# A graph network with a mixture of experts on one core: the tiles' up-projection in plain float32, and its units with two pairs of PSUM banks

## Chip, cores and metric

The kernel runs on one NeuronCore of a Trainium2 chip. Five engines work side by side, each with its own queue, in order: TensorE (PE: matmuls and transposes), VectorE (DVE), ScalarE (ACT), GpSimd (POOL) and SyncE (SP, which issues most transfers). They meet by semaphores. Results of PE land in PSUM, eight banks of 128 partitions by 512 float32; everything else is in SBUF. The metric is device time in microseconds (us) of one execution.

## The reference, cut to what matters

```python
B, N, D = 8, 1024, 128            # 8 graphs of 1024 nodes, 128 features
x = x + gnn(layernorm(x), adj)    # 3 layers: m = h @ weight[i]; a = A^T m; h = GRU(a, h)
y = layernorm(x)
gate = y @ Wg + bg                # 8 experts, the best two of them for every node
_, idx = top_k(gate, 2)
mask = one_hot(idx, 8).sum(-2)
h = gelu(einsum('td,edh->teh', y, W1) + b1)      # up-projection, D=128 -> H=256
out = einsum('teh,ehd->ted', h, W2) + b2         # down-projection, 256 -> 128
x = x + einsum('ted,te->td', out, mask)          # all of it in float32
```

## The kernel before, in words

Graphs 0 to 7 pass one after the other through the three layers (`graph(b)`, on every engine). There PE works in float32r: a float32 value is split into a high and a low part, and a product is made of three matmuls (high x high, high x low, low x high).

The experts are worked off sparsely for graphs 0 to 6. Each node's row is scattered by POOL (`scatter`, indirect transfers) into a list in HBM that is sorted by expert, and a table on the chip (`tab_e`, `tab_x`) says of each half tile (256 rows) to which expert it belongs and where it starts. The 36 tiles of 512 rows run in two stretches: tiles 0 to 23 (graphs 0 to 4) between graphs 6 and 7, and tiles 24 to 35 (graphs 5 and 6) after graph 7. Graph 7 itself, the last, is worked off densely at the end: 16 *units*, each one expert on one half (512 nodes) of the graph, with the sum weighted by the selection.

A tile's way, written as software pipeline `step(s, n)` on each engine:

- SP (L443 on) loads two row numbers from `tab_x` into registers and issues the transfers of tile n+4 into `xg`; it stores tile n-1's result `yo` into `sorted_y`.
- PE (L1332 on) transposes tile n+2 into a bank `XT`, makes the up-projection of tile n+1 into the banks `U` (per half and per 128 hidden features three float32r matmuls of 256 columns: 12 per tile), and the down-projection of tile n in plain float32 (8 matmuls of 128 columns, with the weights `w2_all` as the moving side, chosen by a register).
- ACT (L736 on) copies tile n+2 out of `XT` as its high part `xT_hi`, and makes the GELU of tile n+1 with a bias from `b1_all`, chosen by two registers.
- DVE (L1070 on) adds b2 to tile n-1's result (`yo`), subtracts `XT - xT_hi` into `xT_lo` for tile n+2, and copies the two experts' weights, high and low part (512 columns each), out of `w1_all` into the slot `w1[k]` of tile n+2. Then come the *extras* of the step: the routing of graphs 5, 6 or 7 (residual, norm, gates, places, tables), the conversion of the last adjacency matrix, sums of finished graphs (`totals`). Two register loads from `tab_e` for tile n+3 close the step. `w1` has two slots, `XT` and `U` two banks each.

W1 comes by one transfer into `stage`; DVE splits it once (`split_first`, L971, in graph 6) into `w1_all`. After the sums for tiles, POOL gathers the tiles' results back (`gather`, 16 indirect transfers per graph, in this order of its queue: graphs 0, 1, 2, a quarter of 3, then `scale(LAST)`, which the last graph's norm needs, then the rest). `totals` on DVE add them to x, graph by graph; those of graphs 4, 5 and 6 stand behind units 0, 8 and 13.

A unit (`unit_up`, `unit_down` on PE, `unit` on ACT and DVE) is: six float32r matmuls of 512 columns into the pair of banks `U`, two GELUs on ACT, eight plain float32 matmuls of 128 columns into a bank `Y`, four weighted adds on DVE. PE's order is down(u), up(u+1):

```python
            for u in range(len(UNITS)):
                unit_down(u)
                if u == 0:
                    for c2 in range(2):
                        bias_rows(c2)
                if u + 1 < len(UNITS):
                    unit_up(u + 1)
```

## Time and profile before

| what | value |
|---|---|
| three runs | 718.81, 711.28, 720.14 us; median 718.81 |
| the profiled execution | 714.26 us, of which the span from the first to the last instruction is 712.5 us |
| PE busy | 650.5 us, 91% |
| DVE, ACT, POOL busy | 510.5, 334.4, 338.9 us: 72%, 47%, 48% |
| the chain of work that ended last | PE 65%, DVE 13%, ACT 7%, POOL 4%, DMA 4% |
| mean granted TensorE clock | 0.980 |

The span has these parts: graphs 0 to 6 until about 409 us, the first stretch of tiles from 415.7 to 518.5, graph 7 until 570.5, the second stretch until 635.4, and the units until the end. A row of the timeline reads: start, length, engine, line of the kernel, operation, out <- in, shapes, count, and in brackets the time the engine stood idle before it and who released it. Records of matmuls overlap, since each includes its way through the array; the distance from one start to the next is what a matmul costs in a row of them. `ag_hi`, `ag_lo`, `hN_hi`, `hN_lo` are, in the tiles' stretches, the places of `xT_hi`, `xT_lo` and the two slots of `w1`; `A` there holds `w1_all`, and `rt` and `zt` are the GELU's outputs.

### The profile page before, as it was taken

How to read it: one execution, taken by the hardware profiler on the slowest of the kernel's cores; microseconds unless marked ns; L12 is line 12 of the kernel's file. 1: busy time of each engine (PE TensorE's matmuls, PEld its weight loads, DVE VectorE, ACT ScalarE, POOL GpSimd, SP SyncE). 2: the span in 40 equal slices, each digit the busy share in tenths (PEclk: the TensorE clock that was granted, in tenths of full speed). 3: DMA queues.
4: the chain of work that ended last, by engine and by line, in shares of the span. 5: the costliest groups of instructions: out<-in, count | busy, mean ns of one | idle time of the engine just before them, and what ended most of it. 6: DMA issues, size and time to landing. Idle time of an engine off the chain costs nothing.

```text
span 712.5 us, 12321 instructions
## 1 busy us (share of the span) xinstructions
PE 650.5 (91%) x3689; PEld 549.3 (77%) x3689; DVE 510.5 (72%) x1199; ACT 334.4 (47%) x633; POOL 338.9 (48%) x336
## 2 busy tenths in 40 slices
PE   2899999999999999999999979898899988888786
PEld 1678788778778878878877769898887777877665
DVE  3567787997898898898788788767636767554233
ACT  2145437437437536635733765654433353732322
POOL 2112322256546636636637704601717757777720
PEclk9999999999999999999999999999999989998999
DMA  8411912212411511511342265753522256642221
GB/s 280 166 60 54 297 53 92 96 53 91 153 46 52 196 41 49 200 45 49 107 124 68 67 237 160 241 153 122 161 78 53 73 148 172 175 140 79 57 63 44
DMA packets 58622, 81.89 MB, mean 115 GB/s; under 512 B 9136, under 2 KB 44606, under 8 KB 58558
## 3 DMA queue, kind: packets, MB, share of 16 engines
q1 hardware_dynamic: 47952, 64.77, 28.0%
q0 software_dynamic: 7168, 14.69, 7.0%
q10 hardware_dynamic: 3438, 1.65, 0.9%
q8 instruction: 31, 0.51, 0.3%
q14 instruction: 33, 0.27, 0.1%
HBM read 57.76 MB, written 23.33 MB: 114 GB/s over the span
## 4 chain that ended last, share of the span: by engine, by line
PE 65%; DVE 13%; ACT 7%; POOL 4%; issue 4%; DMA 4%; DVEq 1%; ACTq 1%; SPq 0%; POOLq 0%
PE banks L1252 22%; PE banks L1245 17%; PE banks L1378 7%; PE banks L1423 5%; PE banks L1355 5%; PE banks L1209 3%; POOL got L603 3%; DMA x<-in_x_dram 2%; PE banks L1413 2%; PE banks L1228 2%; ACT rt L778 1%; ACT zt L778 1%; PE banks L1340 1%; DVEq L995 1%; ACT rt L714 1%
## 5 line engine op out<-in xcount | busy, mean ns | idle before, releaser
L584 POOL DMA_INDIRECT sorted_x<-xr,rows_now x112 | 114.5, 1023 | 90.0 <-DVEq L902 58.5
L1245 PE MATMUL banks<-A,hN_hi 128*128 128x512 f32 x384 | 153.6, 400 | 0.2
L1245 PE MATMUL banks<-A,hN_lo 128*128 128x512 f32 x384 | 150.3, 391 | 0.0
L603 POOL DMA_INDIRECT got<-sorted_y,slots x112 | 110.6, 987 | 53.3 <-issue 47.6
L571 POOL TENSOR_TENSOR zh<-zt,hT 128x512 f32<-128x512 f32 x42 | 55.1, 1312 | 168.7 <-ACT zt L716 168.6
L1245 PEld LDWEIGHTS banks<-A,hN_hi 128*128 128x128 f32 x384 | 72.3, 188 | 17.4 <-DVE hN_lo L963 2.8
L1245 PEld LDWEIGHTS banks<-A,hN_lo 128*128 128x128 f32 x384 | 72.4, 188 | 14.4
L702 ACT ACTIVATE ag_hi<-banks 128x512 fp32r<-128x512 f32 x48 | 28.6, 596 | 116.1 <-PE banks L1245 116.1
L1007 DVE TENSOR_TENSOR ag_lo<-banks,ag_hi 128x512 fp32r<-128x512 f32 x48 | 32.5, 688 | 43.8 <-ACT ag_hi L702 43.2
L1252 PE MATMUL banks<-hT_hi,wh_hi 128*128 128x512 f32 x144 | 60.0, 416 | 3.6 <-DVE hT_lo L828 2.4
L1252 PE MATMUL banks<-ag_hi,wi_hi 128*128 128x512 f32 x144 | 59.0, 410 | 2.6 <-DVE ag_lo L1007 2.6
L822 DVE TENSOR_SCALAR A<-stage 128x1024 fp32r<-128x1024 int32 x64 | 59.0, 952 | 0.0
L714 ACT ACTIVATE rt<-banks,brz 128x512 f32<-128x512 f32 x48 | 33.2, 691 | 54.6 <-PE banks L1252 53.8
L1252 PE MATMUL banks<-hT_hi,wh_lo 128*128 128x512 f32 x144 | 57.7, 400 | 0.0
L1252 PE MATMUL banks<-hT_lo,wh_hi 128*128 128x512 f32 x144 | 57.5, 399 | 0.0
L1252 PE MATMUL banks<-ag_hi,wi_lo 128*128 128x512 f32 x144 | 57.1, 397 | 0.0
L1252 PE MATMUL banks<-ag_lo,wi_hi 128*128 128x512 f32 x144 | 56.9, 395 | 0.0
L1083 DVE TENSOR_TENSOR yo<-banks,b_all 128x256 f32<-128x256 f32 x72 | 27.1, 418 | 33.3 <-PE banks L1378 22.7
L1150 DVE SCALAR_TENSOR_TENSOR x<-banks,sel,x 128x128 f32<-128x128 f32 x64 | 18.0, 344 | 40.9 <-PE banks L1423 40.9
L724 ACT ACTIVATE rt<-rt,bcol 128x512 f32<-128x512 f32 x48 | 34.9, 726 | 23.9 <-DVE rt L1021 23.8
L1355 PE MATMUL banks<-ag_hi,hN_lo 128*128 128x256 f32 x144 | 33.9, 317 | 8.4 <-DVE hN_lo L1096 8.4
L1039 DVE SCALAR_TENSOR_TENSOR rt<-zt,rt 128x512 f32<-128x512 f32 x48 | 33.1, 690 | 9.8 <-ACT rt L724 9.8
(191 smaller groups left out, 1440.0 us busy)
## 6 DMA issues: line engine op xcount, KB each, us to landing
stage<-in_adj_dram SPq DMA_DIRECT2D x64, 512.0 KB, 4.4
xg<-sorted_x SPq DMA_DIRECT2D x72, 128.0 KB
sorted_y<-yo SPq DMA_DIRECT2D x36, 256.0 KB
out_dram<-x SPq DMA_DIRECT2D x7, 512.0 KB
sorted_x<-zeros SPq DMA_DIRECT2D x18, 128.0 KB
sorted_x<-xr,rows_now POOLq DMA_INDIRECT x112
got<-sorted_y,slots POOLq DMA_INDIRECT x112
x<-in_x_dram ACTq DMA_DIRECT2D x2, 512.0 KB, 7.7
```

Of the source, the lines that this page charges most:

```text
L571: nc.gpsimd.tensor_tensor(zh[c][:, :], zt[c][:, :], hidden(l, hT)[:, c, :], ALU.mult).then_inc(zh_done, 1)
L584: nc.gpsimd.indirect_dma_start(out=sorted_x[round_of(b)], out_offset=bass.IndirectOffsetOnAxis(ap=rows_now[:, t, k:k + 1].bitcast(U32), ax ...
L603: nc.gpsimd.indirect_dma_start(out=got[:, q % 2, t, j, :], out_offset=None, in_=sorted_y[r], in_offset=bass.IndirectOffsetOnAxis(ap=y_rows ...
L714: nc.scalar.activation(rt[c][:, :], R, ACT.Sigmoid, bias=brz[:, 0:1]).then_inc(r_done, 1)
L724: nc.scalar.activation(rt[c][:, :], rt[c][:, :], ACT.Tanh, bias=bcol[:, 2:3]).then_inc(n_done, 1)
L822: nc.vector.tensor_scalar(A[b % 2 if b < LAST else 0][:, t, :], stage[:, t % STG, :], 0, None, ALU.not_equal).then_inc(a_made, 1)
L1039: nc.vector.scalar_tensor_tensor(out=rt[c][:, :], in0=zt[c][:, :], scalar=1.0, in1=rt[c][:, :], op0=ALU.subtract, op1=ALU.mult).then_inc(v ...
L1245: ins = nc.tensor.matmul(AG[c], h[:, t, :], A[b % 2 if b < LAST else 0][:, t, CH * c:CH * c + CH], start=(t == 0 and h is hidden(l, hN_hi) ...
L1252: ins = nc.tensor.matmul(dst, w, r, start=(start and i == 0), stop=(stop and i == 2))
L1355: ins = nc.tensor.matmul(U[c][:, part(h, SUB)], w, v[j][:, part(h, SUB)], start=(i3 == 0), stop=(i3 == 2))
L1378: ins = nc.tensor.matmul(y_bank(s, m)[:, t, :], g[k][c][:, P * t:P * t + P], w2_all[:, bass.ds(e[t // ST], 1), c, :].rearrange("p o d -> p ...
L1423: ins = nc.tensor.matmul(Y[k][:, t, :], gd[k][c][:, P * t:P * t + P], w2_all[:, e, c, :], start=(c == 0), stop=(c == HC - 1))
```

## The change

1. The tiles' up-projection is one plain float32 matmul for each half and each 128 hidden features (4 per tile instead of 12). `xT` is one copy by ACT; DVE's subtraction is gone.
2. W1 lies whole in `w1_raw`, in the space of the odd graphs' adjacency matrix, with the bias in two more columns per expert (`RW` = 258). DVE copies 258 columns per half into the slot instead of 512. The GELU takes its bias from the slot, so DVE's copy also waits for the GELU two tiles before. ACT loads no registers.
3. One instruction loads both registers of a tile, on SP, DVE and PE, without the check of bounds behind it.
4. The units keep float32r; the split of W1 for them is made in eight pieces, one per expert, in the second stretch of tiles, after graph 7 is done with its adjacency matrix.
5. The units alternate between two pairs of banks (3 and 6; 1 and 4). up(0) is issued ahead of the last tile's down, up(1) behind it, and then down(u), up(u+2).
6. W1 and the bias (now two transfers) start behind graph 5's last aggregation rather than behind the conversion for graph 6. The tables lie in the odd adjacency matrix's space, too. The last matrix's transfers no longer wait for the split.

```diff
-        SELT, BIAS = [bank(0), bank(7)], [bank(3).rearrange("p (t d) -> p t d", t=CT), bank(6).rearrange("p (t d) -> p t d", t=CT)]
+        SELT, BIAS = [bank(0), bank(7)], [bank(i).rearrange("p (t d) -> p t d", t=CT) for i in (0, 7)]
+        UD = [[bank(3), bank(6)], U]
...
+        RW = HC * P + HC
+        w1_raw = mem.over("w1_raw", [P, E, RW], F32, "A1")
...
@@ block.sync
-            sp.wait_ge(a_made, 8 * LAST)
-            sp.dma_start(w1_raw, W1.rearrange("e d h -> d e h")).then_inc(w1_in, 16)
             sp.wait_ge(ag_full, 6 * (LAST - 1))
+            sp.dma_start(w1_raw[:, :, 0:HC * P], W1.rearrange("e d h -> d e h")).then_inc(w1_in, 16)
+            for c in range(HC):
+                sp.dma_start(w1_raw[:, :, HC * P + c], b1[:, P * c:P * c + P].rearrange("e j -> j e"), allow_slow_non_contiguous=True).then_inc(w1_in, 16)
             sp.dma_start(w2_all[:, :, :, :], W2.rearrange("e (c h) d -> h e c d", h=P)).then_inc(w2_in, 16)
-            sp.dma_start(b1_all[:, :], b1.rearrange("e (c j) -> j (e c)", j=P), allow_slow_non_contiguous=True).then_inc(b1_in, 16)
...
@@ block.scalar, step and the end
-                    nc.scalar.activation(xT_hi[turned_at(s, m)][:, :], XT[turned_at(s, m)], ACT.Copy).then_inc(x_hi, 1)
+                    nc.scalar.activation(xT[turned_at(s, m)], XT[turned_at(s, m)], ACT.Copy).then_inc(x_turned, 1)
...
-                    e = [nc.values_load(of(tab_e, PARTS * m + h), engines=[ENGINE.Activation], min_val=0, max_val=E - 1) for h in range(PARTS)]
...
-                            ins = nc.scalar.activation(g[p][c][:, part(h, SUB)], U[c][:, part(h, SUB)], ACT.Gelu, bias=bias[h][:, 0, c:c + 1])
+                            ins = nc.scalar.activation(g[p][c][:, part(h, SUB)], U[c][:, part(h, SUB)], ACT.Gelu, bias=w1[p][:, h, HC * P + c:HC * P + c + 1])
...
+            unit(0)
             for c2 in range(2):
...
-            for u in range(len(UNITS)):
+            for u in range(1, len(UNITS)):
                 unit(u)
...
@@ block.vector
-            def split_first():
-                dve.wait_ge(w1_in, 16)
-                dve.wait_ge(ag_full, 6 * (LAST - 1))
...
+            def split_first(e):
+                dve.wait_ge(ag_full, 6 * B)
+                nc.vector.tensor_copy(w1_all[:, e, 0:HC * P], w1_raw[:, e, 0:HC * P]).then_inc(w_high, 1)
+                dve.wait_ge(w_high, e + 1)
+                nc.vector.tensor_tensor(w1_all[:, e, HC * P:2 * HC * P], w1_raw[:, e, 0:HC * P], f32(w1_all[:, e, 0:HC * P]), ALU.subtract).then_inc(w_low, 1)
...
-                return [nc.values_load(of(tab_e, PARTS * m + h), engines=[ENGINE.DVE], min_val=0, max_val=E - 1) for h in range(PARTS)]
+                return nc.values_load_multi_w_load_instructions(
+                    tab_e[0:1, PARTS * m:PARTS * m + PARTS], engines=[ENGINE.DVE], min_val=0, max_val=E - 1,
...
-                        if l == 2 and c == 0 and b == LAST - 1:
-                            split_first()
...
-                    dve.wait_ge(x_hi, m + 1)
-                    j = turned_at(s, m)
-                    nc.vector.tensor_tensor(xT_lo[j][:, :], XT[j], f32(xT_hi[j][:, :]), ALU.subtract).then_inc(x_lo, 1)
+                    if m == 0:
+                        dve.wait_ge(w1_in, 16 + 16 * HC)
                     need(dve, u_full, 2 * m - 2)
+                    need(dve, g_made, 2 * m - 2)
                     dve.sem_inc(passed_by["dve"], 1)
                     for h in range(PARTS):
-                        e = expert[m][h]
-                        ins = nc.vector.tensor_copy(w1[k][:, h, :], f32(w1_all[:, bass.ds(e, 1), :].rearrange("p o c -> p (o c)")))
+                        ins = nc.vector.tensor_copy(w1[k][:, h, :], w1_raw[:, bass.ds(expert[m][h], 1), :].rearrange("p o c -> p (o c)"))
...
+                if s == 1 and 0 <= i < E:
+                    split_first(i)
...
@@ block.tensor
+            def unit_up(u):
+                k = u % 2
+                c2, e = UNITS[u]
+                for c in range(HC):
+                    need(pe, d_gelu, HC * (u - 2) + c + 1)
...
+                        ins = nc.tensor.matmul(UD[k][c], w, v[:, c2, :], start=(j == 0), stop=(j == 2))
+                    ins.then_inc(d_up, 1)
...
-                            hi, lo = w1[p][:, h, P * c:P * c + P], w1[p][:, h, HC * P + P * c:HC * P + P * c + P]
-                            for i3, (w, v) in enumerate(((hi, xT_hi), (hi, xT_lo), (lo, xT_hi))):
-                                ins = nc.tensor.matmul(U[c][:, part(h, SUB)], w, v[j][:, part(h, SUB)], start=(i3 == 0), stop=(i3 == 2))
+                            ins = nc.tensor.matmul(U[c][:, part(h, SUB)], w1[p][:, h, P * c:P * c + P], xT[j][:, part(h, SUB)],
+                                                   start=True, stop=True)
...
+                if s == 1 and m == M - 1:
+
+                    pe.wait_ge(x_turned, M)
+                    pe.wait_ge(w_low, E)
+                    pe.wait_ge(late_lo, 2)
+                    unit_up(0)
...
             pe.wait_ge(g_made, 2 * M)
-            unit_up(0)
+            unit_up(1)
...
             for u in range(len(UNITS)):
+                if u == 1:
+                    pe.wait_ge(yo_made, M)
                 unit_down(u)
...
-                if u + 1 < len(UNITS):
-                    unit_up(u + 1)
+                if u + 2 < len(UNITS):
+                    unit_up(u + 2)
```

On DVE, in a step of the first stretch, this stands between one step's extras and the next before the change (`ISA` are register instructions; `ag_lo` is `xT_lo`, `hN_lo` a slot of `w1`, `A` the split weights):

```order
L995 TENSOR_LOAD tab_e
L995 ISA x2
L995 TENSOR_LOAD tab_e
L995 ISA x2
L1083 ISA
L1083 TENSOR_TENSOR yo_135<-banks,b_all 128x256
L1083 ISA
L1083 TENSOR_TENSOR yo_135<-banks,b_all 128x256
L1091 TENSOR_TENSOR ag_lo_71<-banks,ag_hi_69 128x512
L1096 ISA
L1096 COPY hN_lo_67<-A_57 128x512
```

With the change the same place on DVE reads (`w_1` is a slot of `w1`, `w_raw` the whole weights):

```order
L996 TENSOR_LOAD tab_e
L1084 ISA
L1084 TENSOR_TENSOR yo_136<-banks,b_all 128x256
L1084 ISA
L1084 TENSOR_TENSOR yo_136<-banks,b_all 128x256
L1096 ISA
L1096 COPY w_1_131<-w_raw 128x258
L1096 ISA
L1096 COPY w_1_131<-w_raw 128x258
```

One load with its checks and the subtraction have gone, and the copies are 258 columns wide.

On PE, at the seam of the last tile and the units, before the change (L1378 is the last tile's down, L1413 up(0), L1397 the selection's transposes, L1423 down(0)):

```order
L1378 MATMUL banks<-w_all,zt_75 128x128
L1378 MATMUL banks<-w_all,zt_74 128x128
L1378 MATMUL banks<-w_all,zt_75 128x128
L1413 MATMUL banks<-hT_hi_60,A_57 128x512
L1413 MATMUL banks<-hT_lo_62,A_57 128x512
L1413 MATMUL banks<-hT_hi_60,A_57 128x512 x2
L1413 MATMUL banks<-hT_lo_62,A_57 128x512
L1413 MATMUL banks<-hT_hi_60,A_57 128x512
L1397 MATMUL banks<-ident_bf,sel_bf 8x128 x8
L1423 MATMUL banks<-w_all,rt_72 128x128
```

With the change PE has, from the second last tile's down (L1397 now) to the last tile's, up(0) in L1338:

```order
L1397 MATMUL banks<-w_all,rt_71 128x128
L1397 MATMUL banks<-w_all,rt_72 128x128
L1338 MATMUL banks<-hT_hi_59,A_55 128x512
L1338 MATMUL banks<-hT_lo_61,A_55 128x512
L1338 MATMUL banks<-hT_hi_59,A_55 128x512 x2
L1338 MATMUL banks<-hT_lo_61,A_55 128x512
L1338 MATMUL banks<-hT_hi_59,A_55 128x512
L1385 TENSOR_LOAD tab_e
L1397 ISA
L1397 MATMUL banks<-w_all,zt_73 128x128
```

up(0) has moved one tile's down ahead; behind that down the same five rows stand once more, as up(1), ahead of the selection's transposes.

## Rows read from the trace of the kernel before

**Rows 1.** Table by stretches: stretch, length, busy us (count) per engine, PEclk, DMA, GB/s

```profile
415.70:518.50 102.80, 95.59 (x793) 92.70 (x794) 73.76 (x205) 56.34 (x132) 34.99 (x34) 0.97 0.56 179
...
570.50:610.30 39.80, 30.97 (x222) 29.06 (x220) 26.44 (x68) 21.20 (x49) 26.79 (x27) 0.87 0.56 162
610.30:635.40 25.10, 24.58 (x198) 23.18 (x198) 18.80 (x42) 12.44 (x29) 19.31 (x20) 1.00 0.57 165
635.40:651.50 16.10, 12.45 (x69) 10.32 (x68) 6.11 (x14) 4.89 (x8) 12.14 (x14) 0.79 0.26 73
651.50:706.40 54.90, 44.79 (x286) 36.85 (x286) 19.42 (x60) 17.19 (x27) 23.44 (x25) 1.00 0.20 55
```

**Rows 2.** Timeline of PE, one undisturbed tile of the first stretch

```profile
464.04 0.60 PE L1340 MATMUL banks<-ident,xg 128*128 128x128 f32 x4
...
464.60 0.28 PE L1355 MATMUL banks<-ag_lo,hN_hi 128*128 128x256 f32 x1
...
465.92 1.95 PE L1378 MATMUL banks<-w_all,zt 128*128 x16
467.70 0.60 PE L1340 MATMUL banks<-ident,xg 128*128 128x128 f32 x4
```

**Rows 3.** Timeline of all engines, a norm on DVE and PE behind it

```profile
442.19 1.63 DVE L803 BATCH_NORM_STATS2 r_st<-x 128x6 f32<-128x128 f32 x8
...
446.75 0.68 DVE L1091 TENSOR_TENSOR ag_lo<-banks,ag_hi 128x512 fp32r<-128x512 f32 x1
...
447.35 0.76 DVE L1096 CAST hN_hi<-A 128x512 fp32r x2
...
448.16 0.39 PE L1355 MATMUL banks<-ag_hi,hN_hi 128*128 128x256 f32 x1 [1.75 <-DVE hN_hi L1096]
```

**Rows 4.** Timeline, second stretch: POOL's scale, ACT behind it, PE; POOL's last gather

```profile
603.15 1.68 POOL L575 TENSOR_TENSOR r_rstd<-r_veps,mhalf 128x8 f32<-128x8 f32 x1
...
605.14 3.19 ACT L655 ACTIVATE xr<-x,r_shift,r_rstd 128x128 f32<-128x128 f32 x8 [2.15 <-POOL r_shift L577]
...
610.32 0.39 PE L1355 MATMUL banks<-ag_hi,hN_lo 128*128 128x256 f32 x1 [2.23 <-DVE hN_lo L1096]
...
681.23 1.03 POOL L603 DMA_INDIRECT got<-sorted_y,slots  x1 [0.30 <-issue]
```

**Rows 5.** Timeline of PE and ACT, one unit of the tail

```profile
651.57 2.05 PE L1423 MATMUL banks<-w_all,rt 128*128 128x128 f32 x16 [0.78 <-ACT rt L778]
...
653.69 0.40 PE L1413 MATMUL banks<-hT_lo,A 128*128 128x512 f32 x1
...
654.42 1.32 ACT L778 ACTIVATE zt<-banks,b_all 128x512 f32<-128x512 f32 x2 [2.90 <-PE banks L1413]
...
654.62 0.39 PE L1413 MATMUL banks<-hT_hi,A 128*128 128x512 f32 x1
...
655.79 2.05 PE L1423 MATMUL banks<-w_all,zt 128*128 128x128 f32 x16 [0.78 <-ACT zt L778]
```

**Rows 6.** One line's instructions: DVE's register loads (ns min/median/max, first and last start)

```profile
L995 DVEq TENSOR_LOAD <-tab_e x72: 297/304/887, 406.2 to 625.0; - x72
L995 DVEq FUSED_REGOPS  x72: 190/190/197, 406.7 to 625.3; - x72
```

**Rows 7.** One line's instructions: SP's issue of the bias transfer

```profile
L486 SPq DMA_DIRECT2D b_all<-in_L_ffn_b_dram x1: 4152/4152/4152, 354.6 to 354.6; - x1
```

**Rows 8.** Timeline: the end of the split on DVE, the first up on PE

```profile
410.15 2.29 DVE L976 TENSOR_TENSOR A<-w_raw,A 128x2048 fp32r<-128x2048 f32 x1
...
415.75 0.39 PE L1355 MATMUL banks<-ag_hi,hN_hi 128*128 128x256 f32 x1 [2.69 <-DVE hN_hi L1096]
```

**Rows 9.** Timeline of PE: the first unit's down

```profile
638.22 2.02 PE L1423 MATMUL banks<-w_all,rt 128*128 128x128 f32 x16 [2.16 <-ACT rt L778]
```

**Rows 10.** DMA issues: the last graph's stores, KB each, us to landing

```profile
out_dram<-x SPq DMA_DIRECT2D x2, 256.0 KB, 2.3
```

**Rows 11.** One line's instructions: the down-projection's weight loads (ns)

```profile
L1378 PEld LDWEIGHTS banks<-w_all,rt x288: 186/192/333, 420.7 to 631.5; 128*128 128x128 f32 x144
```

More of the change, by code:

```diff
@@ L238, in gnn_ffn @@
         yo = [mem.over(f"yo{i}", [P, CT, P], F32, f"zh{i}") for i in range(2)]
-        xT_hi, xT_lo = ag_hi, ag_lo
+        xT = [mem.over(f"xT{i}", [P, CH], F32, f"ag_hi{i}")[:, :] for i in range(2)]
         most_rows = max(ROUND_GRAPHS) * W
@@ L443, in pad, with rows_of @@
                              zeros[:, :, :].to_broadcast([P, ST, P])).then_inc(padded, 16)
+            def rows_of(m):
+                return nc.values_load_multi_w_load_instructions(
+                    tab_x[0:1, PARTS * m:PARTS * m + PARTS], engines=[ENGINE.SP], min_val=0, max_val=SPARE,
+                    skip_runtime_bounds_check_because="the table is clamped to its range where it is made")[1]
             def step(s, n):
@@ L451, in step @@
                     sp.sem_inc(passed_by["sp"], 1)
-                    row = [nc.values_load(of(tab_x, PARTS * m + h), engines=[ENGINE.SP], min_val=0, max_val=SPARE) for h in range(PARTS)]
+                    row = rows_of(m)
                     if m == FIRST_TILE[r]:
@@ L744, in step @@
                     p = m % 2
-                    e = [nc.values_load(of(tab_e, PARTS * m + h), engines=[ENGINE.Activation], min_val=0, max_val=E - 1) for h in range(PARTS)]
-                    act.sem_inc(passed_by["act"], 1)
-                    bias = [b1_all[:, :].rearrange("p (e c) -> p e c", e=E)[:, bass.ds(e[h], 1), :] for h in range(PARTS)]
                     need(act, down, m - 1)
@@ L776, in unit @@
                     act.wait_ge(d_up, HC * u + c + 1)
-                    at = HC * e + c
-                    nc.scalar.activation(gd[k][c], U[c], ACT.Gelu, bias=b1_all[:, at:at + 1]).then_inc(d_gelu, 1)
+                    nc.scalar.activation(gd[k][c], UD[k][c], ACT.Gelu, bias=w1_raw[:, e, HC * P + c:HC * P + c + 1]).then_inc(d_gelu, 1)
             input_apply(0)
@@ L785, in _ @@
                 graph(b)
-            act.wait_ge(b1_in, 16)
             for n in body(0):
@@ L994, in experts_of @@
             def experts_of(m):
-                return [nc.values_load(of(tab_e, PARTS * m + h), engines=[ENGINE.DVE], min_val=0, max_val=E - 1) for h in range(PARTS)]
+                return nc.values_load_multi_w_load_instructions(
+                    tab_e[0:1, PARTS * m:PARTS * m + PARTS], engines=[ENGINE.DVE], min_val=0, max_val=E - 1,
+                    skip_runtime_bounds_check_because="the table is clamped to its range where it is made")[1]
             def graph(b):
@@ L1365, in step @@
                     aggregate(LAST, 0, 1, 0)
+                if s == 1 and m == M - 1:
[3 more added lines that the diff above has]
+                    unit_up(0)
                 if there(s, m):
                     k = m % 2
-                    e = [nc.values_load(of(tab_e, PARTS * m + h), engines=[ENGINE.PE], min_val=0, max_val=E - 1) for h in range(PARTS)]
+                    e = nc.values_load_multi_w_load_instructions(
+                        tab_e[0:1, PARTS * m:PARTS * m + PARTS], engines=[ENGINE.PE], min_val=0, max_val=E - 1,
+                        skip_runtime_bounds_check_because="the table is clamped to its range where it is made")[1]
                     pe.wait_ge(g_made, 2 * m + 2)
```

56 lines of the change are left out of this document (20 added, 36 removed).

## The prediction

> **What bounds the kernel now.** I read the table by stretches first, then the timeline of TensorE (PE) inside each stretch, then the other engines where PE waits. Up to 409 us (all graphs but the last) the change touches nothing but a few transfers, so three stretches count.
>
> *The two stretches of tiles* (24 tiles from 415.7 us, 12 from 570.5 us). In the first, PE is busy 95.59 of 102.80 us at a granted clock of 0.97; VectorE (DVE) 73.76 [rows 1]. One undisturbed tile takes 467.70 - 464.04 = 3.66 us of PE: transposes, twelve up-projection matmuls, then 16 down-projection ones from 465.92 in 1.78 [rows 2]. The 7.2 us without PE are mostly waits for DVE: a tile needs a subtraction (0.68) and two weight copies (0.76) there, behind the extras of the routing; after a norm begun at 442.19, PE stood 1.75 us until the copy of 447.35 was made [rows 3]. So PE bounds the stretch and DVE punctures it; a mean clock of 0.97 says that about 6% of the stretch ran at the lower of the two levels (1.2 instead of 2.4 GHz).
>
> The second stretch (570.5 to 610.3) is looser: PE 30.97 of 39.80, clock 0.87 [rows 1]. It is pinned by GpSimd (POOL): `scale` stands in POOL's queue behind gathers and runs at 603.15; ScalarE (ACT) waits for it until 605.14, applies the norm for 3.19, and the tile behind reaches PE only at 610.32 [rows 4].
>
> *The tail*, 16 units from 635.4: period 655.79 - 651.57 = 4.22 us. The last up matmul starts at 654.62; streaming takes (654.62 - 653.69)/4 = 0.23, but the next down starts 1.17 later, behind ACT's GELU [rows 5]. PE loses 1.17 - 0.23 = 0.94 per unit. One pair of banks forces this: a unit's up cannot be ahead of the former unit's GELU.
>
> **The change, part by part.**
>
> *Plain float32 up-projection.* Twelve matmuls of 256 columns, each (465.92 - 464.60)/11 = 0.12, 1.44 in all [rows 2], become four in plain float32. The trace has plain float32 in the down-projection, where the code's 8 matmuls are 16 records of 1.78/16 = 0.111 for 128 columns [rows 2]; so two records per matmul. A unit's float32r up streams 512 columns in 0.233 [rows 5], 0.058 per 128: a plain record of 0.111 passes its columns about twice. At 256 columns the cost isn't shown. From below: twice the 0.111, 8 x 0.222 = 1.78. From above: twice the 0.12, 8 x 0.24 = 1.92. I take the 512-column stream, which passes as many columns: 8 x 0.233 = 1.87, **+0.43 per tile** (+0.34 to +0.48).
>
> The Trainium skill, page "FP8 and Floating Point Precision", section "TensorE Precision Notes", says that true float32 takes four passes through the array, which speaks against this edit: three products become four passes. By that rule 1.44 x 4/3 = 1.92, an estimate, +0.48 per tile or 17 us in all, where my value makes 15.5; the records above agree with four.
>
> *What leaves DVE.* Per tile the subtraction, and of each weight copy half its columns (512 to 258). A copy of 258 isn't shown: between nothing saved and half saved of 0.76; I take 0.5 for two. Two register loads (0.30 each, with a check of 0.19 behind) become one without the checks [rows 6]; PE and SyncE too, and ACT's go. DVE's work on a tile falls by about 0.9, and by some 0.6 of register loads. PE needs 3.66 + 0.43 = 4.09. From the end of one down to the up that needs the copied weights PE has transposes, an up, a down and transposes of its own, over 4 us; DVE needs yo (some 0.75) and 0.5 of copies. The other 2.8 hold the extras. The norm's stall of 1.75 then has no cause, and the longest other extras are about as long as the norm. I let nearly all stalls of DVE go.
>
> *A new wait:* the copy also waits for the GELU of the tile two before, which now reads its bias from that slot. Behind it in DVE's queue stand the extras and the next yo; PE waits for the copy. That GELU ends about 1 us after its up, while DVE arrives after the down that follows (1.78) and yo: hidden. Uncovered it would cost under 1 us per tile.
>
> *Weights and bias by DMA.* SyncE's one element-wise bias transfer (4.15 us to issue) becomes two, ahead of W2 [rows 7]. They start near 353 us, used at 414: hidden by 50 us. Were that cover gone, each us that they are late would cost one.
>
> *The split of W1* leaves the head of the first stretch. Its second half ran until 410.15 + 2.29 = 412.44, and PE's first up waited until 415.75 for what DVE did behind it: three pieces of graph 6, the subtraction and the copies [rows 8]. Without the split the pieces of graph 6 can start when ACT has their input, which I put at 0.5 earlier (bounds 0 and 2.29); the subtraction is 0.6 between starts (446.75 to 447.35 [rows 3]) and the copies are 0.2 shorter than before: **-1.2**. The split returns as eight pieces, about 0.6 each, in DVE's second stretch, where DVE has 26.44 busy of 39.80 [rows 1] and loses 0.9 per tile: nothing.
>
> *Units.* up(0) moves ahead of the last tile's down, up(u+2) behind down(u). PE then finds its GELU done. ACT's 17.19 and DVE's 19.42 busy of 54.90 [rows 1] stay under a new period of 4.22 - 0.94 = 3.28.
>
> **The sum**, against the profile's span of 712.5 us:
>
> 1. First tile stretch: +24 x 0.43 = +10.3; idle -7.2; the clock of 0.97 gives back 0.03 x 102.8 = 3.1; start -1.2. That is -1.2; I keep 0.7 of stalls: **-0.5**. If no stall goes: +9.1.
> 2. Last graph: its PE chain only shifts; its last DVE pieces come 0.8 earlier (no subtraction, shorter copies), and the gathers with them.
> 3. Second stretch: `scale` moves with the gathers, -1.3. The tile behind needs ACT's turn and the GELU before it, no longer DVE's subtraction and copies: another -0.7. So PE resumes 2.0 earlier. Five ups remain: +2.2; 0.5 idle there goes [rows 1]: **-0.3**, whatever happened before 603.
> 4. Tail: from 635.4 PE needs 15 x 3.28 + one down of 1.8 + 0.5 and 2.0 for the two bias steps = 53.5, ending at 688.9 instead of 706.47 + 1.8 = 708.3 (706.47 is the last down's start, 13 periods of 4.22 after 651.57): -19.4. Of it 13 x 0.94 = 12.2 are GELU waits; the rest is the start, where PE stood 2.16 [rows 9] and ran at 0.79 [rows 1]. The last 256 KB store (2.3 to land) [rows 10] now follows a 512 KB one by about 1 us instead of 3: +1. **-18.4**.
>
> Floor: POOL's last gather starts at 681.23 [rows 4], now 680; with a landing like that store's 2.3 or a little more the last total can run near 683 to 684, when unit 13's add (684 in my count) is due. It just doesn't bind; a faster tail would gain nothing.
>
> Sum: -0.5 - 0.3 - 18.4 = **-19.2**, a span of 693.3. The profiled execution took 714.26, the runs 711.28 to 720.14, median 718.81: -19.2 gives 695.1 by the profile and 699.6 by the median. I predict **698**. About 2% (14.4 us) is what a measurement of this kernel tells from no change.
>
> **Rivals.**
>
> *A. The stalls stay* (term 1 at +9 instead of -0.5). For it: a wait put down to DVE may have had GELU or the transposed rows behind it; PE's own tile is longer. Against: DVE's share falls from 72% [rows 1] to about half. About 708; same.
>
> *B. The last gather binds.* POOL's floor has under 1 us to spare. If graph 7 or `scale` moves the gathers, the last total, two units' adds and two stores still follow them, and each us that the gather lands after 684 comes off the 18.4. From 5 us on the verdict is same; 9 us gives 707. For it: the gathers are the one chain that the change doesn't shorten. Against: they start with graph 7's end, which I have 0.5 to 1.3 earlier.
>
> *C. Slower: weight loads of plain float32 aren't hidden.* With d added per tile the sum is 24d - 11.5 in the first stretch (7.2, 3.1 and 1.2 off), 5d - 2.0 in the second, -18.4 in the tail: 29d - 31.9. It is zero at d = 1.1 and slower by 2% from d = 1.6 on, records of 0.38. A weight load's record is 0.192 long [rows 11]; wholly unhidden it makes a record of 0.425, d = 1.96 and +25: 744. Against: the down's records follow each other at 0.111, less than one such load, so loads overlap there.
>
> *D. The change doesn't do what it says*: a multi-register load that is still two. Then DVE keeps 0.5 per tile, within its slack: no more than 3 us.
>
> **How the numbers follow.** Forecast (690 to 704, own range): 0.66; better still (clock fully up, ups at 1.78): 0.04; A 0.16; B 0.10; C 0.04. Faster: 704 is the bound; forecast, most of it, and better: 0.68. Same: A, B and the forecast's upper edge: 0.28. Slower: 0.04. Range 688 to 709: low is ups at 1.78 (-3) and a low run (-7); high takes in A and B.
>
> **What would show it.** Up of eight records at 0.22 to 0.24 and a tile period of about 4.1 with PE's idle under 2 us in the first stretch; PE resuming near 608 after `scale`; units 3.3 apart with no wait for ACT; a clock of 1.00 from 635 on. It is wrong if the records are over 0.3, if PE still waits for DVE's copies, or if the last totals wait for POOL.

## The result

The changed kernel took 687.58 us (median; 685.20 to 688.27) where the kernel before took 716.10 beside it: a ratio of 0.960, 95% interval 0.9525 to 0.9672. A later repetition gave 686.57 against 718.05, 0.956 (0.954 to 0.959). It is faster by 28.5 us in the first comparison and 31.5 in the second. The profiled span fell from 712.5 to 686.5, by 26.0; forecast were 19.2, and the stated range began 0.4 above the result. The direction and the tail came as forecast. The forecast gain in the first stretch of tiles, its head included, was 6.2 us too small.

The table by stretches of the kernel after (columns as in [rows 1]: stretch, length, busy us and count of PE, its weight loads, DVE, ACT, POOL, then PEclk, DMA, GB/s): tiles, second stretch before and behind ACT's late norm, and the units.

```profile
415.30:517.40 102.10, 101.92 (x730) 95.90 (x731) 54.12 (x185) 59.23 (x133) 34.34 (x34) 1.00 0.56 181
564.50:602.40 37.90, 28.53 (x192) 25.75 (x192) 24.90 (x74) 19.84 (x46) 26.88 (x28) 0.95 0.62 181
602.40:625.50 23.10, 23.01 (x156) 21.61 (x157) 12.25 (x31) 13.26 (x31) 17.75 (x18) 0.93 0.50 143
...
645.00:681.00 36.00, 36.00 (x256) 33.23 (x255) 17.36 (x54) 14.53 (x22) 22.95 (x24) 1.00 0.25 68
```

PE now has 0.18 us of idle in the first stretch, at full clock, and none in the units (645 to 681 us). The next rows are PE's timeline of the kernel after: its first up (against [rows 8]), one undisturbed tile (against [rows 2]), and the start of graph 7.

```profile
415.37 1.99 PE L1365 MATMUL banks<-xT,w 128*128 128x256 f32 x8 [1.00 <-DVE w L1096]
...
442.46 0.60 PE L1352 MATMUL banks<-ident,xg 128*128 128x128 f32 x4
442.90 1.89 PE L1365 MATMUL banks<-xT,w 128*128 128x256 f32 x8
444.63 1.95 PE L1397 MATMUL banks<-w_all,rt 128*128 x16
446.41 0.60 PE L1352 MATMUL banks<-ident,xg 128*128 128x128 f32 x4
...
517.41 0.47 PE L1254 MATMUL banks<-hT_hi,wh_hi 128*128 128x512 f32 x1
```

A tile takes 446.41 - 442.46 = 3.95 us (before 3.66), its up 444.63 - 442.90 = 1.73 (before 1.44). DVE around the same norm that cost PE 1.75 us in [rows 3], and the one line of its register loads (against [rows 6]: 36 loads of 0.53 instead of 72 of 0.30 with 72 checks of 0.19):

```profile
440.19 0.49 DVE L1096 COPY w<-w_raw 128x258 f32 x2
440.59 1.64 DVE L805 BATCH_NORM_STATS2 r_st<-x 128x6 f32<-128x128 f32 x8
...
443.88 0.74 DVE L1084 TENSOR_TENSOR yo<-banks,b_all 128x256 f32<-128x256 f32 x2
444.54 0.48 DVE L1096 COPY w<-w_raw 128x258 f32 x2
```
```profile
L996 DVEq TENSOR_LOAD <-tab_e x36: 524/531/920, 405.1 to 615.8; - x36
```

The copies are made at 445.0, and PE needs them at 446.85: the norm costs nothing now. Second stretch (against [rows 4]) and one unit (against [rows 5]), in rows of POOL, ACT and PE:

```profile
595.46 1.68 POOL L581 TENSOR_TENSOR r_rstd<-r_veps,mhalf 128x8 f32<-128x8 f32 x1
597.96 3.19 ACT L661 ACTIVATE xr<-x,r_shift,r_rstd 128x128 f32<-128x128 f32 x8 [6.71 <-POOL r_shift L583]
602.49 3.45 PE L1365 MATMUL banks<-xT,w 128*128 128x256 f32 x8 [5.94 <-ACT rt L757]
...
674.01 0.94 POOL L609 DMA_INDIRECT got<-sorted_y,slots  x1 [0.31 <-issue]
```
```profile
654.83 1.32 ACT L780 ACTIVATE rt<-banks,w_raw 128x512 f32<-128x512 f32 x2 [1.85 <-PE banks L1338]
655.26 1.95 PE L1433 MATMUL banks<-w_all,zt 128*128 128x128 f32 x16
656.96 0.48 PE L1338 MATMUL banks<-hT_hi,A 128*128 128x512 f32 x1
658.43 1.95 PE L1433 MATMUL banks<-w_all,rt 128*128 128x128 f32 x16
...
679.26 1.95 PE L1433 MATMUL banks<-w_all,zt 128*128 128x128 f32 x16
```

Units are 3.17 apart and ACT waits for PE, not PE for ACT. Against the kernel before, by the starts of the same instructions (graph 7's first row is at 524.07 there, the end of its tiles, where the units begin, at 633.88; in the kernel after 517.41, and 627.20 with the 1.48 of the up(0) that is ahead of the last down taken off):

| stretch | forecast | measured |
|---|---|---|
| up to the first up (415.75 to 415.37) | -1.2 | -0.4 |
| first tiles, to graph 7 (108.32 to 102.04) | +0.7 | -6.3 |
| graph 7 | 0 | +0.1 |
| second tiles (62.72 to 62.60, from the first transposes) | -0.3 | -0.1 |
| units to the end of the span (78.62 to 59.3) | -18.4 | -19.3 |

### The profile page after: what moved, and what is told of

Same layout as the page of the kernel before. It is cut to its first block, busy times and chain, and to the rows that moved or that the text cites. A ratio compares the mean times of both kernels' runs of the same rounds, so it can differ in the third digit from the quotient of the medians.

```text
span 686.5 us, 11110 instructions
## 1 busy us (share of the span) xinstructions
PE 646.5 (94%) x3545; PEld 546.5 (80%) x3545; DVE 479.8 (70%) x1177; ACT 335.7 (49%) x633; POOL 339.5 (49%) x336
## 4 chain that ended last, share of the span: by engine, by line
PE 73%; DVE 11%; POOL 5%; ACT 4%; issue 4%; DMA 2%; ACTq 1%; DVEq 0%; SPq 0%; POOLq 0%
PE banks L1254 22%; PE banks L1247 19%; PE banks L1397 8%; PE banks L1365 8%; PE banks L1433 4%; PE banks L1211 4%; PE banks L1338 3%; POOL got L609 3%; PE banks L1352 2%; PE banks L1230 2%; ACT rt L720 1%; DVE rt L1042 1%; DVE hT L1046 1%; DMA rt<-in_L_ffn_bg_dram 1%; POOL sorted_x L590 1%
## 5 line engine op out<-in xcount | busy, mean ns | idle before, releaser
L1365 PE MATMUL banks<-xT,w 128*128 128x256 f32 x288 | 70.3, 388 | 10.2 <-ACT rt L757 5.9
L1365 PEld LDWEIGHTS banks<-xT,w 128*128 128x128 f32 x288 | 53.0, 194 | 17.8 <-issue 6.5
L1020 DVE SCALAR_TENSOR_TENSOR rt<-banks,bcol,rt 128x512 f32<-128x512 f32 x48 | 35.9, 749 | 10.9 <-ACT rt L720 10.0
```

The lines of the kernel that those rows point to most:

```text
L1020: nc.vector.scalar_tensor_tensor(out=rt[c][:, :], in0=HN, scalar=bcol[:, 5:6], in1=rt[c][:, :], op0=ALU.add, op1=ALU.mult).then_inc(t_done, 1)
L1365: ins = nc.tensor.matmul(U[c][:, part(h, SUB)], w1[p][:, h, P * c:P * c + P], xT[j][:, part(h, SUB)], start=True, stop=True)
```

## The experiments

Two distances are compared, since the first up came between 411.3 and 416.5 us in these profiles, behind nearly the same work. *Tiles* is the time from the first to the 24th down of the first stretch (23 periods). In the runs with the tiles of the kernel after it is 96.00 to 96.04, but the kernel before and before_two_pairs, which have the same tiles, are 1.5 apart (101.64 and 100.11), so a difference from the kernel before is good to some 1.5 us only. *Rest* is from graph 7's first matmul to the end of the span. Medians stand beside those of the kernel before in the same comparison. The profiled execution of the kernel before, at 714.26 us, is faster than all of these medians, so gains by the traces come out smaller than gains by the medians.

| run | median (before) | tiles | rest |
|---|---|---|---|
| before | 718.5, 717.7, 718.1, 717.5 | 101.64 | 188.4 |
| after | 687.58 (716.10) | 96.00 | 169.1 |
| after_again | 686.57 (718.05) | 96.04 | 169.8 |
| after_one_pair | 706.06 (718.53) | 96.04 | 185.5 |
| before_two_pairs | 693.57 (718.53) | 100.11 | 169.7 |
| after_dve_pass | 689.06 (718.53) | 97.03 | 170.3 |
| after_two_loads | 687.16 (718.53) | 96.33 | 169.0 |
| after_pass_loads | 695.14 (717.67) | 100.63 | 170.2 |
| after_f32r_up | 680.14 (717.67) | 89.13 | 167.4 |
| before_one_load | 706.48 (718.05) | 94.84 | 187.0 |
| before_tiny_sub | 709.25 (717.54) | 97.63 | 185.5 |
| before_load_pairs | 688.61 (717.54) | 94.78 | 168.7 |
| before_load_pairs_early | 687.99 (717.54) | 95.31 | 168.7 |
| after_scale_early | 686.29 (717.67) | 96.03 | 167.2 |
| after_scale_sum_early | 683.73 (717.67) | 96.04 | 165.7 |
| after_sum2_late | 683.16 (718.05) | 96.01 | 166.4 |

**The units, taken out and put in alone.**

```diff
-        UD = [[bank(3), bank(6)], U]
+        UD = [U, U]
...
-                if u + 2 < len(UNITS):
-                    unit_up(u + 2)
+                if u + 1 < len(UNITS):
+                    unit_up(u + 1)
```

The second run makes the opposite edit in the kernel before.

> The kernel after with its units as before: one pair of banks, up(u+1) behind down(u), up(0) behind the last tile's down. Theory (the second pair of banks is worth the whole of the tail's gain): units 4.2 apart again, and the span grows from 686.5 by 18 to 21 us, to 705 to 707. Rival (part of the gain in the tail comes from the earlier start of the stage and from the gathers, not from the banks): the growth is only the GELU wait of 0.94 in 13 to 15 units, 12 to 14 us, to about 700.

> The kernel before with nothing but the new units: two pairs of banks, up(0) and up(1) around the last tile's down. Theory (the parts add up): 712.5 falls by 19 to 20 us, to about 693; tiles unchanged with their stalls. Rival (the last gather binds, since here it starts at 681.2 and not at 674.0): the last totals stand in DVE's queue until the gather lands, near 685, and the gain is 3 us or more smaller, 696 or above.

The rest grew by 16.4 us without the second pair and fell by 18.7 with it alone. The span of the first run, 703.0, lies between the theory's 705 to 707 and the rival's 700; that of the second, 692.6, is what its theory said. PE's timeline of the first units with one pair shows the wait again, and units 4.18 apart:

```profile
631.53 2.02 PE L1431 MATMUL banks<-w_all,rt 128*128 128x128 f32 x16 [2.16 <-ACT rt L780]
...
637.98 2.02 PE L1431 MATMUL banks<-w_all,zt 128*128 128x128 f32 x16 [0.87 <-ACT zt L780]
...
642.16 2.05 PE L1431 MATMUL banks<-w_all,rt 128*128 128x128 f32 x16 [0.78 <-ACT rt L780]
```

So the forecast's 18.4 is right for the profiled execution of the kernel before. 16.4 is less because there the first units ran at full clock (1.00 in 627.2:644) where the kernel before ran at 0.81 around the same wait of 2.16 (633.9:651.5): from the first unit's down to the third's it is 642.16 - 631.53 = 10.63 there and 651.57 - 638.22 = 13.35 before [rows 5, rows 9], 2.7 us more. The old order paid that in one of the two executions and not in the other. In before_two_pairs the last gather started at 680.76 and cost nothing, since the last sum ran at 683.37 without a wait: the rival there fell. By the medians the second pair is worth 25.0 us in the kernel before (718.53 to 693.57), where the profiled spans say 19.9, and 18.5 to 19.5 in the kernel after; where those 5 us lie no trace shows.

**What leaves VectorE: each part put back, then both.** One more pass per tile (first diff); two loads with checks as before (second, of which VectorE's part is shown: the run has the same on SyncE and TensorE, so it tests the loads of three engines together).

```diff
+                    dve.wait_ge(x_turned, m + 1)
+                    nc.vector.tensor_tensor(ag_lo[turned_at(s, m)][:, :], xT[turned_at(s, m)], xT[turned_at(s, m)], ALU.subtract)
                     need(dve, u_full, 2 * m - 2)
```
```diff
-                return nc.values_load_multi_w_load_instructions(
+                return [nc.values_load(of(tab_e, PARTS * m + h), engines=[ENGINE.DVE], min_val=0, max_val=E - 1) for h in range(PARTS)]
```

> The kernel after with one more pass of 128 x 512 per tile on VectorE, ahead of the weight copies, in the place of the old subtraction; its result is used by nobody. Theory (the first stretch lost its stalls because VectorE was relieved of the subtraction): behind the norm and the other long extras the weight copies are late again, and the first stretch grows by 3 to 8 us. Rival (TensorE's own longer tile, 3.95 instead of 3.66, hides VectorE's work, and the subtraction is of no account): 2 us or less.

> The kernel after with two single register loads per tile, each with its check, on SyncE, VectorE and TensorE, in place of one load of both. Theory (a load costs little where an engine has slack): 0 to 3 us more than 686.5. Rival (the loads were a good part of what made VectorE and TensorE late): 5 us or more.

> The kernel after with both the pass of 128 x 512 per tile on VectorE and the two single register loads with their checks: VectorE has nearly its old work per tile, TensorE keeps the plain float32 up-projection. Theory (VectorE's relief as a whole removed the stalls): the first stretch grows by 7 to 13 us, most of the stalls of before. Rival (the longer tile on TensorE covers them): 4 us or less.

The tiles grew by 1.0 and by 0.3, and by 4.6 with both: not a sum but a threshold. Behind the first tiles PE waits for DVE's copies once with the pass (0.75), never with the loads, and three times with both. (From the first up to graph 7 the growth is 2.4, 1.5 and 6.7; the difference stands ahead of the first down.) In the trace with both, from PE's waits in 410 to 530 (us in total, times, longest; one of them, 1.98, is ahead of the first up):

```profile
PE banks L1363 <- DVE w L1094: 5.2, 4, 2.0
```

That run took 108.71 us from the first up to graph 7, as long as the kernel before. Its growth of 6.7 is just under the theory's 7 to 13, and by the tiles, 4.6, it lies between theory and rival. The pass alone came out nearer the rival's number, and the two loads alone as their theory said (687.16 us, no more than the kernel after). No run puts the wide copies back, so what their narrowing is worth by itself stays open.

**The up-projection's price.** The tile's matmuls as before, on rounded operands; what VectorE and ScalarE do is that of after. The products with a low part are replaced by the high one.

```diff
-                            ins = nc.tensor.matmul(U[c][:, part(h, SUB)], w1[p][:, h, P * c:P * c + P], xT[j][:, part(h, SUB)],
-                                                   start=True, stop=True)
+                            for i3 in range(3):
+                                ins = nc.tensor.matmul(U[c][:, part(h, SUB)], w1[p][:, h, P * c:P * c + P], xT[j][:, part(h, SUB)],
+                                                       start=(i3 == 0), stop=(i3 == 2))
```

> The kernel after with three float32r matmuls of 256 columns per half and 128 features, as before, in place of one plain float32 matmul; weights and rows are rounded as they are copied, and the two products with a low part are replaced by the high one again, so that the precision of the split is left out; VectorE's and ScalarE's work is that of after. Theory (after's stretch is TensorE's own work, and the up-projection costs 0.29 more per tile): the tile falls to 3.66, the first stretch by up to 7 us and the whole by 5 to 9 us. Rival (VectorE or ScalarE would bind again as soon as the tile is shorter): 3 us or less.

```profile
415.75 1.69 PE L1366 MATMUL banks<-ag_hi,w 128*128 128x256 f32 x12 [1.38 <-DVE w L1096]
...
511.15 0.47 PE L1254 MATMUL banks<-hT_hi,wh_hi 128*128 128x512 f32 x1
```

511.15 - 415.75 = 95.40 us against 102.04: plain float32 costs 6.6 us in 24 tiles, 0.28 each (0.30 by the tiles of the table), and no stall of DVE's comes back with the shorter tile: behind the first up PE waits 0.63 and 0.17 for ACT and for nobody else. The theory held. The same run splits the change in this stretch in two: 108.32 to 95.40, -12.9, by what DVE is relieved of (with it go PE's and SP's second loads and ACT's); plain float32, +6.6. The same stretch, first of the kernel before, then of this run (columns as in [rows 1]), has the same number of PE's records in both:

```profile
415.75:524.07 108.32, 101.17 (x826) 97.61 (x827) 74.46 (x207) 57.06 (x133) 34.99 (x34) 0.97 0.55 175
```
```profile
415.75:511.15 95.40, 94.59 (x826) 93.53 (x827) 54.02 (x184) 57.55 (x133) 34.34 (x34) 1.00 0.60 194
```

PE's idle fell by 6.3 us, from 7.15 to 0.81, and its busy time by 6.6.

**The register load alone, the subtraction alone.** In the kernel before: one load of both registers on VectorE; or the subtraction on 8 of 512 columns.

```diff
-                return [nc.values_load(of(tab_e, PARTS * m + h), engines=[ENGINE.DVE], min_val=0, max_val=E - 1) for h in range(PARTS)]
+                return nc.values_load_multi_w_load_instructions(
+                    tab_e[0:1, PARTS * m:PARTS * m + PARTS], engines=[ENGINE.DVE], min_val=0, max_val=E - 1,
```
```diff
-                    nc.vector.tensor_tensor(xT_lo[j][:, :], XT[j], f32(xT_hi[j][:, :]), ALU.subtract).then_inc(x_lo, 1)
+                    nc.vector.tensor_tensor(xT_lo[j][:, 0:8], XT[j][:, 0:8], f32(xT_hi[j][:, 0:8]), ALU.subtract).then_inc(x_lo, 1)
```

> The kernel before with one register load per tile on VectorE instead of two with checks, and nothing else. Theory (VectorE's parts don't add: each alone fits under TensorE's tile nearly everywhere, and either one missing frees most of the stalls): the first stretch falls by 3 to 6 us from 108.3. Rival (the subtraction alone makes the stalls): 2 us or less.

> The kernel before with the subtraction per tile made on 8 columns of 512, so that the low part of the other columns is left out; both register loads stay. Theory (VectorE's queue, register loads counted, was full in the first stretch, and anything of half a microsecond or more per tile that leaves it brings the like): the first stretch falls by 4 to 7 us from 108.3. Rival (only the register loads counted, since they stand behind a chain of waits): 2 us or less.

The load took 6.8 us off the tiles (5.9 by the stretch, the upper edge of the theory) and the subtraction 4.0 (3.2 by the stretch, between the theory's 4 and the rival's 2); against the 100.11 of before_two_pairs it is 5.3 and 2.5. One load on one engine made the whole kernel 11.6 us faster by the medians, a ratio of 0.985 (0.982 to 0.987). By the profiled spans it is 9.6: 6.8 in the tiles, 1.4 ahead of them and 1.4 in the rest. What DVE stands idle just ahead of yo, in 24 steps, fell from 25.6 us to 18.6. DVE's timeline of the same place shows why: the last of a chain of extras and the next yo, first in the kernel before, then with one load.

```profile
487.60 0.24 DVE L959 TENSOR_TENSOR slots<-row_in,row_gone 128x80 int32<-128x80 f32 x1
489.45 0.76 DVE L1083 TENSOR_TENSOR yo<-banks,b_all 128x256 f32<-128x256 f32 x2 [1.60 <-PE banks L1378]
```
```profile
483.50 0.24 DVE L959 TENSOR_TENSOR slots<-row_in,row_gone 128x80 int32<-128x80 f32 x1
484.27 0.76 DVE L1085 TENSOR_TENSOR yo<-banks,b_all 128x256 f32<-128x256 f32 x2 [0.53 <-issue]
```

The gap shrinks from 1.60 to 0.53. Before, it is put down to PE, but DVE was a whole tile behind: the down whose result this yo takes began at 482.74 and is 1.78 long [rows 2]; the one from 486.87 is taken by the next yo, at 491.44. What filled the gap were the loads and their checks, one behind the other, as the one-line views of before in 487:489.4 and in the next step, 489.5:494, show:

```profile
L995 DVEq TENSOR_LOAD <-tab_e x2: 298/314/329, 487.6 to 488.3; - x2
L995 DVEq FUSED_REGOPS  x2: 190/190/190, 488.0 to 489.0; - x2
L995 DVEq SEQ_ASSERT  x2: 23/23/23, 488.2 to 489.2; - x2
```
```profile
L995 DVEq TENSOR_LOAD <-tab_e x2: 304/306/308, 490.0 to 490.6; - x2
```

The first pair began at 487.6, with the last of the extras, and ran on while DVE stood. The second ran beside DVE's yo, subtraction and copies, and cost nothing: no extras stood ahead of it. The Trainium skill, page "Perfetto Trace Analysis", section "Sequencer Loop", says that an engine instruction is pushed into a queue and a control instruction is carried out by the sequencer itself; the second pair agrees. That the chain of extras, each waiting for the one ahead, holds the sequencer up in the first case is argued from the start at 487.6, not shown.

**Load and units together, without the plain float32 up-projection.** The two edits above in the kernel before; then also the two edits of the next part.

> The kernel before with the single register load on VectorE and the new units, and with its float32r up-projection, subtraction and wide copies as they were. Theory (the load and the two pairs of banks are all of the gain, and the plain float32 up-projection gives with one hand what it takes with the other): the span of the run with one load, 702.9, falls by the 18.7 us that the units gave before, to about 684, no more than after's 686.5. Rival (the plain float32 up-projection and what leaves VectorE with it carry a part of the gain): 690 us or more.

> As the run before it, with the last graph's scale behind three quarters of gather 2 and both halves of the first sum behind the second layer. Theory (the gathers' chain is the end's floor in this kernel as in after): 2 to 4 us less, about 681. Rival (VectorE's fuller queue in the second stretch eats it): 1 us or less.

688.61 against after's 687.58 and 686.57, and spans of 686.6 and 686.5: with load and units alone nearly the whole gain is there, and all the rest of the change (plain float32, no subtraction, narrower copies, the moved split, the loads of PE, SP and ACT) is worth some two microseconds net. The theory's 684 was missed by 2.4, of which 2.1 stand ahead of the first down, where the code is that of the run with one load (421.42 against 419.35); its claim that these two parts carry the gain held, and the rival's 690 was not reached. The early scale brought nothing here, against its theory: POOL then waited 5.36 us for DVE's norm, and the last gather came only 0.35 earlier against graph 7.

**What sets the end now.** In the kernel after, PE waits 5.94 us in the second stretch behind ACT's wait for POOL. Three edits one upon the other:

```diff
-            for q in range(3):
+            for q in range(2):
                 gather(q, 0, T)
-            gather(3, 0, 2)
+            gather(2, 0, 6)
             scale(LAST)
-            gather(3, 2, T)
-            for q in range(4, LAST):
+            gather(2, 6, T)
+            for q in range(3, LAST):
```
```diff
-                        totals("G", l)
+                    if b == LAST and l == 1:
+                        total(0, 0)
+                        total(0, 1)
```
```diff
-        SUMS_AT = {0: ("G", 1), 1: ("F", FIRST_TILE[1] + 1), 2: ("F", FIRST_TILE[1] + 4), 3: ("F", FIRST_TILE[1] + 8),
+        SUMS_AT = {0: ("G", 1), 1: ("F", FIRST_TILE[1] + 1), 2: ("F", FIRST_TILE[1] + 6), 3: ("F", FIRST_TILE[1] + 8),
```

> The kernel after with GpSimd's scale of the last graph moved ahead, from behind gather (3, first quarter) to behind three quarters of gather 2. Theory (ScalarE's wait of 6.7 us for it goes, but the last gather, which starts at 674.0 as before, then bounds the end): 0.5 to 2 us less than 686.5. Rival (nothing but TensorE's wait of 5.9 us and the slow clock behind it set the second stretch): 7 us less, about 679.5.

> As the run with the early scale, and both halves of the first graph's sum made after the second layer of the last graph rather than one half behind the third layer, so that gather 2 has no wait of 3.75 us for its buffer. Theory (the gathers' chain is the floor): the last gather starts about 3.4 us earlier and the span falls by 3 to 5 us against the kernel after, to about 682. Rival (the floor isn't the gathers): no less than the run with the early scale alone.

> As the run with the early scale and the early first sum, and the sum of graph 2 two tiles later, so that VectorE's weight copies no longer stand behind a sum that waits for gather 2 (5.5 us there). Theory (the last gather is the floor now): TensorE's wait of 2.9 us in the second stretch goes and its last down ends 3 to 4 us earlier, but the end moves by 1 us or less, and VectorE waits for the last gather by 3 us or more. Rival (no floor): the span falls by 3 to 4 us, from 681.6 to about 678.

The rest fell by 1.9 us, by 3.4 and by 2.7, the first two as their theories said. With the early scale ACT's wait is gone, but the next stands in its place: on DVE the sum of graph 2 waits for its gather, and PE for the copies behind it (DVE and PE, early scale):

```profile
595.76 0.69 DVE L983 TENSOR_TENSOR got<-got 128x512 f32<-128x512 f32 x1 [4.94 <-DMA got<-sorted_y,slots]
```
```profile
598.48 3.68 PE L1365 MATMUL banks<-xT,w 128*128 128x256 f32 x8 [2.90 <-DVE w L1096]
```

With that sum two tiles later, the sum of graph 3 does the same at 611.63 (a wait of 8.05 on DVE, 3.80 on PE at 614.34), so PE gained nothing; that part of the theory was wrong, and DVE's wait for the last gather came to 1.64 instead of 3. At the end DVE now waits for the last gather too (last sum, early scale and early first sum):

```profile
673.22 0.69 DVE L983 TENSOR_TENSOR got<-got 128x512 f32<-128x512 f32 x1 [1.18 <-DMA got<-sorted_y,slots]
```

The chain of 112 gathers is the floor: in the three runs the span ends 10.95, 10.97 and 10.94 us after the start of the last gather (672.65, 670.63, 670.46), and 10.93 after it in before_load_pairs, where DVE waits 1.07 for it; in the kernel after, which doesn't wait, it is 12.49. A fourth edit, the last tile's down of the first stretch ahead of half an aggregation, so that the first gather can start sooner:

```diff
-                    pe.wait_ge(g_made, 2 * STRETCH[0][1] - 1)
-                    aggregate(LAST, 0, 1, 0)
...
+                if s == 0 and m == STRETCH[0][1] - 1:
+                    aggregate(LAST, 0, 1, 0)
```

> As the run before, and the last tile of the first stretch has its down-projection ahead of the second half of the last graph's first aggregation, so that its result is stored 1.8 us earlier, on which the first gather waits. Theory (the chain of gathers sets the end): the last gather starts 1.8 us earlier and the end follows by 1 to 2 us, to about 680. Rival (the chain isn't the bound): 0.

It gave 684.54 us and a rest of 166.0; the gathers started only 1.3 us earlier against graph 7, the last one 0.7: no gain that can be measured. The fastest full version, 683.16 (0.953, interval 0.950 to 0.955), beats the kernel after by some 3 us, and its interval and that of the kernel after (0.954 to 0.959) overlap a little.

## Why the prediction was right and wrong

The sum missed by 6.8 us, 26.0 against 19.2, and nearly all of it lies in its first term: -0.5 forecast, -6.7 measured. Two sizes in that term failed, the plain float32 matmuls (+10.3 forecast, +6.6 measured) and what the stalls were worth (-9.6 and -12.9); its start was -1.2 and -0.4. The point of 698 lay another 3 us above the 695.1 that the sum gave by the profile, toward the median of the first three runs.

- **Tail: right, by the traces.** -18.4 forecast, -18.7 alone, -19.3 in the whole. The period came out at 3.17 instead of 3.28; no wait for ACT was left, as forecast, and the clock stood at 1.00 from 627 to 681. That the kernel before ran its first units at 0.81 in the profiled execution is in this number.
- **The up-projection: over-priced.** +0.43 per tile (bounds 0.34 to 0.48) against 0.28 to 0.30 measured, below the lower bound: eight records of 1.73/8 = 0.216, where the forecast took the 0.233 of a 512-column float32r record and, as its floor, twice the 0.111 of a 128-column one. On 24 tiles that is 3.7 us. The step that failed is pricing the record by these two and taking the doubling as a floor. The four passes that the Trainium skill states (page "FP8 and Floating Point Precision", section "TensorE Precision Notes"), by the prediction's estimate +0.48, lay further off still.
- **What the stalls were worth: under-priced.** 9.6 us of idle and clock (7.2 + 3.1, less the 0.7 that was kept) against the 12.9 that the relief of DVE gave. The step that failed is reading what is to be gained from PE's busy time and mean clock: in busy time slow matmuls count as busy, and so may the tails of records that stand before a short wait. The idle of 7.15 went down to 0.81, about as forecast, but the same 826 records that were busy for 101.17 us before take 94.59 without stalls; a clock of 0.97 explains some 3.3 of these 6.6 us at most, and that the rest are tails is argued, not shown. (The row of [rows 1] stops at 518.5, and the first stretch's tiles end at graph 7's first matmul, 524.07; that changes the idle by 0.1.) The lower clock (0.79, 0.86 and 0.72 in 490:495, 495:500 and 504:510) stood only behind those stalls and went with them.
- **Who made the stalls: half seen.** "PE bounds, DVE punctures" was right, and that nearly all stalls would go was right too. But DVE was counted by its busy 73.76 us, without its register loads: "some 0.6" for one load and two checks fewer was 1.07 behind extras (1.60 to 0.53), and the load by itself is worth 5.9 us in this stretch, the subtraction 3.2. Rival D's "no more than 3 us" holds as it stands: in the kernel after, with everything else gone from DVE, two loads cost 0.3 us in the tiles and 1.5 from the first up.
- **The head:** -1.2 forecast, -0.4 measured: PE waits 1.00 for DVE's copies instead of 2.69, but its transposes had waited 1.55 for their rows, and the granted clock in 409.0:415.4 was 0.58 where it was 1.00 before.
- **Second stretch: right in sum, not in parts.** `scale` came 1.0 earlier against graph 7 (forecast 1.3), the up only 0.1 earlier against `scale` (0.7): PE waits there for ACT's GELU behind the late norm, not for DVE, and then ran at the lower clock (0.61 in 600:607), which cost 3.28 - 1.73 = 1.55. From there to the units PE took 24.71 us instead of 23.56 (610.32 to 633.88 before): 1.15 more, where the sum's terms say 1.7 (2.2 - 0.5). Five ups at +0.29 instead of +0.43 gave back 0.7; the rest came mostly from short halts of PE in the kernel before, 2.28 and 2.31 us from a tile's transposes to its down (614.28 to 616.56, 622.54 to 624.85) where an undisturbed tile takes 1.88, which the forecast's 0.5 of idle didn't hold and which are gone. That these sizes cancelled is luck. PE resumed at 602.5, not near 608, because all of it moved with graph 7.
- **Floor: right.** "A faster tail would gain nothing": the last sum needed no wait at 677.32, 0.7 us after its rows must have been there (674.01 and the 2.6 that the other runs show), and with the early scale, where PE comes some 3 us earlier against graph 7, a wait of 1.73 appeared.
- **Rivals.** A (stalls stay) and C (weight loads unhidden) fell by the trace, B came close without binding. Up records at 0.216 and PE idle of 0.18 us were the signs named beforehand; the period of 3.95 instead of 4.1 was the first hint at the mis-sized term. C's formula drops the 0.7 of stalls that the sum keeps and the 0.5 of idle in the second stretch; by the sum's own terms it is 29d - 31.7, which moves none of its prices by more than 0.2.

## What to carry to other kernels

An engine's own control instructions (here register loads and their checks) can take queue time that its busy share doesn't show; where they stand behind a chain of waiting instructions, look for them in gaps that the profile puts down to somebody else, and price them before anything larger. Parts of an engine's work don't add: put back singly, the pass cost 1.0 us and the loads 0.3, together 4.6; taken out singly, the load brought 6.8 and the subtraction 4.0, where the whole relief brought 12.5 in the tiles. So test the parts alone and together, in both kernels. And price a stall with the slow clock that follows it, by comparing it with a stretch of the same work that has none.

## What the runs showed of the hardware

- Plain float32 with 256 moving columns: 0.216 us from record to record (eight in 1.73), where 128 columns take 0.111 and float32r 0.12 for 256; a tile's four plain matmuls cost 0.28 to 0.30 us more than its twelve float32r ones.
- On DVE one register load of two values takes 0.53 us; behind a chain of extras the gap was 0.53 with it, and 1.60 with two loads of one value each and their checks. Beside running work, in the next step, the two cost nothing.
- Around the same wait of 2.16 us ahead of the first unit's down the granted clock was 0.81 in one execution (633.9:651.5, before) and 1.00 in another (627.2:644, after_one_pair).
- The last gather's rows were there 2.5 to 2.6 us after its start (670.63 to 673.22 with the early scale and first sum, 675.67 to 678.18 in before_load_pairs), where DVE waited for nothing else.
